# A graph network on one core: x W1 in plain float32 with its ordering work unlinked from the tiles, and the x tiles loaded by SP

### Which function is being tuned?

```python
h = x @ W                                  # first layer: 10000x512 times 512x256, float32
deg = segment_sum(w, dst); dinv = where(deg > 0, rsqrt(deg), 0)
out = segment_sum(h[src] * (dinv[src] * w * dinv[dst])[:, None], dst) + b
...
w = einsum('rb,bio->rio', att, basis)      # second layer: 2 relations, 30 bases of 512x512, twice
...                                        # then attention and a mean aggregation, layer norm after each
```

### Which lines change?

The three fp32r products of a tile become one plain float32 product (four matmuls instead of twelve), and VectorE has no part in a tile any more: ScalarE's copy of the turned tile is enough. VectorE's `tiles(n)` calls all go, and TensorE waits for the ordering operands after fixed numbers of tiles (34, 42, 48). Two more chunks are mixed ahead of the lookups, and the 32 chunks behind the lookups are spread over all 59 remaining tiles. SP issues the loads of x and the bases in the order in which TensorE uses them; POOL keeps W1, the stores of h and the small id arrays, whose store and broadcast are now two steps.

```diff
-MIX_D, MIX_PLACE = 5, 10
+MIX_D, MIX_S, MIX_PLACE = 5, 10, 12
+TILES_BY = {"D": 34, "S": 42, "ids": 48}
...
-        xT_hi, xT_lo = sb("xT1_hi", [128, 2, DM], F32R), sb("xT1_lo", [128, 2, DM], F32R)
-        W1_hi, W1_lo = sb("W1_hi", [128, 4, DH], F32R), sb("W1_lo", [128, 4, DH], F32R)
+        xT, W1_sb = sb("xT1", [128, 2, DM]), sb("W1_sb", [128, 4, DH])
...
-            return min(2 * CHUNKS, MIX_PLACE + ET // 2 + (2 * (c + 1 - ET // 2) + 2) // 3)
+            return MIX_PLACE + ET // 2 + (c + 1 - ET // 2) * (2 * CHUNKS - MIX_PLACE - ET // 2) // (NODE_STEPS - ET // 2)
...
-            def take_low(c):
-
-                dve.wait_ge(x_high, c + 1)
-                nc.vector.tensor_tensor(xT_lo[:, c % 2, :], ps_xT[:, :], xT_hi[:, c % 2, :].bitcast(F32), ALU.subtract).then_inc(x_split, 1)
...
-            def take_high(c):
+            def keep_x(c):
                 act.wait_ge(x_turned, c + 1)
                 if c >= 2:
                     act.wait_ge(h_done, c - 1)
-                nc.scalar.activation(xT_hi[:, c % 2, :], ps_xT[:, :], ACT.Copy).then_inc(x_high, 1)
+                nc.scalar.activation(xT[:, c % 2, :], ps_xT[:, :], ACT.Copy).then_inc(x_kept, 1)
...
             for c in range(NODE_STEPS):
-                if c >= 2:
-                    scale_h(c - 2)
-                take_high(c)
+                keep_x(c)
+                if c >= 1:
+                    scale_h(c - 1)
...
-                if c < NODE_STEPS:
-                    load_x(c)
                 store_h(c - 4)
-                if c == tiles_at["transposed"] + 2:
+                if c == TILES_BY["ids"] + 4:
+                    store_ids()
+                if c == TILES_BY["ids"] + 6:
                     spread_ids()
...
                 for k in range(DM // 128):
-                    cut = slice(k * 128, (k + 1) * 128)
-                    nc.tensor.matmul(ps_h[:, 0:DH], xT_hi[:, c % 2, cut], W1_hi[:, k, :], start=k == 0, stop=False)
-                    nc.tensor.matmul(ps_h[:, 0:DH], xT_hi[:, c % 2, cut], W1_lo[:, k, :], start=False, stop=False)
-                    last = nc.tensor.matmul(ps_h[:, 0:DH], xT_lo[:, c % 2, cut], W1_hi[:, k, :], start=False, stop=k == 3)
+                    last = nc.tensor.matmul(ps_h[:, 0:DH], xT[:, c % 2, k * 128:(k + 1) * 128], W1_sb[:, k, :],
+                                            start=k == 0, stop=k == DM // 128 - 1)
...
             for d in "DS":
-                tiles_until(tiles_at["ordering operands " + d])
+                tiles_until(TILES_BY[d])
                 pe.wait_ge(dve_steps, mark["ordering operands " + d])
...
+            def load_x(c):
+                if c >= NODE_STEPS:
+                    return
+                if c >= 4:
+                    sp.wait_ge(x_turned, c - 3)
+                sp.dma_start(x_tiles[:, c % 4, :], rows_of(x, c)).then_inc(x_loaded[c % 4], 16)
...
+            for k in range(MIX_S - 1, MIX_PLACE + 2):
+                load_bases(k)
+            for c in range(NODE_STEPS):
+                load_x(c + 4)
+                for k in range(mixes_by(c - 1), mixes_by(c)):
+                    load_bases(k + 2)
```

More of the change, by code:

```diff
@@ L159, in prepare @@
         stored, flags_loaded = sem("prep_stored"), sem("flags_loaded")
-        W1_loaded, W1_high = sem("W1_loaded"), sem("W1_high")
+        W1_loaded = sem("W1_loaded")
         x_loaded = [sem(f"x_loaded{s}") for s in range(4)]
         h_stored = [sem(f"h_stored{s}") for s in range(4)]
-        x_turned, x_high, x_split, h_done, h_scaled = (sem(n) for n in ("x_turned", "x_high", "x_split", "h_done", "h_scaled"))
-        mark, tiles_at = {}, {}
+        x_turned, x_kept, h_done, h_scaled = (sem(n) for n in ("x_turned", "x_kept", "h_done", "h_scaled"))
+        mark = {}
         def mixes_by(c):
@@ L169, in mixes_by, with rows_of @@
                 return MIX_PLACE + c + 1
-            return min(2 * CHUNKS, MIX_PLACE + ET // 2 + (2 * (c + 1 - ET // 2) + 2) // 3)
+            return MIX_PLACE + ET // 2 + (c + 1 - ET // 2) * (2 * CHUNKS - MIX_PLACE - ET // 2) // (NODE_STEPS - ET // 2)
         RAW, COUNT_D, WEIGHED, COUNT_S, PREFIX, SHIFTED, ORDER_D, ORDER_S, TURNED = range(1, 10)
+        def rows_of(array, c):
+            return array[N - 128:N, :] if c == 0 else array[128 * (c - 1):128 * c, :]
         block = ctx.enter_context(nc.Block())
@@ L298, in _ @@
             mark["node tables"] = link(nc.vector.tensor_tensor(node_f[:, 2, :], node_f[:, 2, :], node_f[:, 3, :], ALU.mult))
-            dve.wait_ge(W1_high, 1)
-            mark["W1 split"] = link(nc.vector.tensor_tensor(W1_lo[:, :, :], h_tiles[:, :, :], W1_hi[:, :, :].bitcast(F32), ALU.subtract))
             dve.wait_ge(pe_steps, SHIFTED)
@@ L326, in pick @@
                         accum_out=found[d][:, t:t + 1]).then_inc(lookup_read, 1)
-            at = [0]
             for t in range(ET):
@@ L333, in _ @@
                     pick(t - 1)
-                    tiles(t % 2)
             pick(ET - 1)
@@ L342, in _ @@
                     edge[:, n, :].unsqueeze(2).broadcast_to([EP, ET, EP]), ALU.is_equal))
-                tiles(1)
                 link(nc.vector.tensor_tensor(same[:, :, :], same[:, :, :],
                                              earlier[0:EP, 0:EP].unsqueeze(1).broadcast_to([EP, ET, EP]), ALU.mult))
-                tiles(1)
                 link(nc.vector.reduce_sum(in_tile[d][:, :], same[:, :, :], AX.X))
-                tiles(1)
             for d in "DS":
@@ L378, in _ @@
                             w_part[:, m, :].unsqueeze(2).broadcast_to([EP, ET, S_TILES]), ALU.mult))
-                mark["ordering operands " + d], tiles_at["ordering operands " + d] = step, at[0]
-                tiles(1)
-            tiles(2)
+                mark["ordering operands " + d] = step
             for d in "DS":
@@ L388, in _ @@
                     sorted_f[d][:, 0:values, :], source[:, 0:values * S_TILES].rearrange("p (a c) -> p a c", a=values)))
-                tiles_at["sorted " + d] = at[0]
                 count = tag[d].tiles
@@ L399, in _ @@
             mark["transposed"] = link(nc.vector.tensor_copy(idsT["S"][:, :], ps_run[0:S_TILES, 128:256]))
-            tiles_at["transposed"] = at[0]
-            tiles(1)
             ids = sorted_f["S"][:, 0, 0:S_TILES]
@@ L410, in _ @@
             link(nc.vector.tensor_tensor(P.scatter[:, :], end_row[:, :], trash[:, :], ALU.add))
-            tiles(3)
             dve.wait_ge(flags_loaded, 32)
@@ L416, in _ @@
                 ids = ids_f[d]
-                tiles(1)
                 link(nc.vector.tensor_tensor(tag[d].same_run[:, 0:m], ids[:, 1:m + 1], ids[:, 0:m], ALU.is_equal))
                 link(nc.vector.memset(tag[d].same_run[:, m:m + 1], 0.0))
-            tiles(NODE_STEPS - at[0])
         @block.scalar
@@ L464, in _ @@
                 keep_mix(k)
-                if k == MIX_PLACE - 2:
-                    act.wait_ge(W1_loaded, 16)
-                    nc.scalar.activation(W1_hi[:, :, :], h_tiles[:, :, :], ACT.Copy).then_inc(W1_high, 1)
             act.wait_ge(dve_steps, mark["node columns"])
             for c in range(NODE_STEPS):
-                if c >= 2:
-                    scale_h(c - 2)
-                take_high(c)
+                keep_x(c)
+                if c >= 1:
+                    scale_h(c - 1)
                 for k in range(mixes_by(c - 1), mixes_by(c)):
                     keep_mix(k)
-            for c in range(NODE_STEPS - 2, NODE_STEPS):
-                scale_h(c)
+            scale_h(NODE_STEPS - 1)
             for slot in range(2):
@@ L491, in _ @@
                                     base=0, pattern=[[-1, 128]], channel_multiplier=1).then_inc(pool_made, 1)
[L493 to L499, removed]
             def store_h(c):
@@ L503, in store_h, with store_ids @@
                 pool.dma_start(rows_of(h_rows, c), h_tiles[:, c % 4, :]).then_inc(h_stored[c % 4], 16)
-            def spread_ids():
+            def store_ids():
                 pool.wait_ge(dve_steps, mark["transposed"])
@@ L511, in spread_ids @@
                     pool.dma_start(seg_dram[d][0:1].rearrange("(a n) -> a n", a=1), minus7[:, :]).then_inc(stored, 16)
+            def spread_ids():
                 pool.wait_ge(stored, 4 * 16)
@@ L519, in _ @@
             pool.wait_ge(dve_steps, mark["lookup one-hots S"])
-            for c in range(4):
-                load_x(c)
-            pool.dma_start(h_tiles[:, :, :], W1.rearrange("(k p) n -> p k n", p=128)).then_inc(W1_loaded, 16)
+            pool.dma_start(W1_sb[:, :, :], W1.rearrange("(k p) n -> p k n", p=128)).then_inc(W1_loaded, 16)
             for c in range(4, NODE_STEPS + 4):
-                if c < NODE_STEPS:
-                    load_x(c)
                 store_h(c - 4)
-                if c == tiles_at["transposed"] + 2:
+                if c == TILES_BY["ids"] + 4:
+                    store_ids()
+                if c == TILES_BY["ids"] + 6:
                     spread_ids()
@@ L546, in turn @@
                 if c:
```

(43 more changed lines are left out.)

### What does the profiler show before the change?

One profiled execution on the slowest core, in us unless ns is written; L12 is line 12 of the kernel. 1 busy time (PEld: TensorE's weight loads), 2 busy tenths in 40 slices (PEclk: granted clock), 3 DMA queues, 4 the chain that ended last, 5 costly groups with the idle time before them and its releaser, 6 DMA issues. The chain is left out here.

```text
span 3015.5 us, 48301 instructions
## 1 busy us (share of the span) xinstructions
PE 2261.7 (75%) x11650; PEld 1784.1 (59%) x11650; DVE 1962.1 (65%) x4350; ACT 1185.9 (39%) x2202; POOL 1152.6 (38%) x1338
## 2 busy tenths in 40 slices
PE   5676567601799998989979979999808900499998
PEld 2355455300488886867768868888606700387886
DVE  7457221467677776868756654444598977666887
ACT  0222123401577776545545541111102233335776
POOL 3111122566655553767711122222000067433665
PEclk9797789555699999999989989999958955699999
DMA  7896787676566665787867762222104489645887
GB/s 217 205 249 170 221 232 195 201 219 198 176 201 200 202 198 190 145 143 144 143 221 245 244 223 87 90 85 83 38 0 133 136 314 353 241 164 192 276 267 228
DMA packets 278610, 562.98 MB, mean 187 GB/s; under 512 B 41862, under 2 KB 84490, under 8 KB 270202
## 3 DMA queue, kind: packets, MB, share of 16 engines
q1 hardware_dynamic: 210714, 398.06, 41.9%
q0 software_dynamic: 63152, 158.25, 21.0%
q10 hardware_dynamic: 4656, 5.64, 0.7%
HBM read 395.21 MB, written 193.51 MB: 195 GB/s over the span
## 5 line engine op out<-in xcount | busy, mean ns | idle before, releaser
L1231 PE MATMUL pM<-w_hi,xT_hi 128*128 128x512 f32 (+1 forms) x1766 | 739.4, 419 | 2.6 <-DVE xT_lo L1531 1.9
L1234 PE MATMUL pM<-w_hi,xT_lo 128*128 128x512 f32 (+1 forms) x1766 | 697.8, 395 | 0.0
L1233 PE MATMUL pM<-w_lo,xT_hi 128*128 128x512 f32 (+1 forms) x1766 | 696.2, 394 | 0.0
L1124 POOL DMA_INDIRECT rows<-rows_r,last_D x316 | 343.3, 1086 | 429.9 <-DMA rows_r<-rows 341.4
L1234 PEld LDWEIGHTS pM<-w_hi,xT_lo 128*128 128x128 f32 x1766 | 334.8, 190 | 79.6
L1231 PEld LDWEIGHTS pM<-w_hi,xT_hi 128*128 128x128 f32 x1766 | 336.0, 190 | 63.2 <-DVE xT_lo L1531 4.1
L1233 PEld LDWEIGHTS pM<-w_lo,xT_hi 128*128 128x128 f32 x1766 | 337.3, 191 | 58.1
L1194 POOL TENSOR_TENSOR rstd<-ve,half 128x1 f32<-128x1 f32 x316 | 206.6, 654 | 351.5 <-DVE ve L1628 350.3
L1219 PE MATMUL pT<-ident,rows 128*128 128x128 f32 x1112 | 164.5, 278 | 233.7 <-DMA rows<-rows_x,gather_D 186.9
L1462 ACT ACTIVATE rows<-y,nb,rstd 128x512 f32<-128x512 f32 x316 | 254.4, 806 | 122.4 <-DMA rows_x<-rows 63.4
L1219 PEld LDWEIGHTS pT<-ident,rows 128*128 128x128 f32 x1112 | 137.6, 143 | 266.8 <-issue 235.0
(11 more groups left out here) (295 smaller groups left out, 4456.3 us busy)
## 6 DMA issues: line engine op xcount, KB each, us to landing
rows<-rows_x SPq DMA_DIRECT2D x316, 256.0 KB, 3.8
bases<-in_L_gnn_basis_dram SPq DMA_DIRECT2D x64, 960.0 KB, 9.4
rows_x<-rows SPq DMA_DIRECT2D x237, 256.0 KB
rows_r<-rows SPq DMA_DIRECT2D x80, 256.0 KB
low_bc<-in_x_dram POOLq DMA_DIRECT2D x79, 256.0 KB, 7.5
rows<-in_x_dram SPq DMA_DIRECT2D x79, 256.0 KB, 2.8
rows_a<-rows SPq DMA_DIRECT2D x79, 256.0 KB, 2.7
rows<-rows_a SPq DMA_DIRECT2D x79, 256.0 KB, 2.7
```

Of the source, the lines that this page charges most:

```text
L1124: pool.indirect_dma_start(out=tile[:, ring.slot(p, step), 0:width], out_offset=None, in_=source, in_offset=bass.IndirectOffsetOnAxis(ap=ta ...
L1231: nc.tensor.matmul(dst[:, 0:width], hi[:, at], high_w(k), start=begin and k == 0, stop=False, skip_group_check=not begin)
L1233: nc.tensor.matmul(dst[:, 0:width], hi[:, at], low_w(k), start=False, stop=False, skip_group_check=not begin)
L1234: last = nc.tensor.matmul(dst[:, 0:width], lo[:, at], high_w(k), start=False, stop=k == k_tiles - 1, skip_group_check=not begin)
```

### How fast was the old version?

| what | value |
|---|---|
| time, median of 3 runs (lowest to highest) | 3014.91 us (3013.62 to 3019.57) |
| the profiled execution: its time; its span | 3017.31 us; 3015.5 us |
| TensorE, VectorE, ScalarE, POOL busy | 75%, 65%, 39%, 38% of the span |
| mean granted clock of TensorE | 0.864 |
| DMA over the whole span | 562.98 MB, mean 187 GB/s |
| loads of the bases, `bases<-in_L_gnn_basis_dram` | x64, 960.0 KB, 9.4 us to landing |
| loads of x in prepare, `low_bc<-in_x_dram` | x79, 256.0 KB, 7.5 us to landing |

### What happened to the run time?

New time over old: 0.9827, so faster.

The changed kernel takes 2962.72 us (median of 4 runs, 2958.64 to 2969.13) where the kernel before took 3014.64 (4 runs, 3013.62 to 3019.57): a ratio of 0.9827 with a 95% interval of 0.9806 to 0.9847, or 52 us less. The forecast was 2989 with a range down to 2970, so the direction was right and the gain was nearly twice as large.

What follows compares the result with a forecast made beforehand. Behind the lookups prepare was taken as DMA-held, with TensorE's limit nearly meeting it: about 258 us against 283, with 5 us earlier, a gain of 25 to 30 us less a few for bubbles, giving 2989 us, range 2970 to 3006.

Steps and rivals of the forecast that it cites:

- about 258 us where it took 283: Prepare behind the lookups: 59 tiles about 230 us plus two ordering passes 28 us, against 283 us before.
- The 5 us added for the lead: Two chunks moved ahead of the lookups, where DMA had room, were to add about 5 us of gain.
- TensorE's own work (3.8 us) or its DMA (3.9 us): Per tile with half a chunk: TensorE 3.8 us at mean clock 0.9, DMA 3.9 us for 0.96 MB at 247 GB/s.
- VectorE freed, stops later, chunks spread: Behind the lookups in prepare: these three effects were to open most of the 53 us of unused DMA time.
- Prepare is held by its DMA wherever bases are being loaded: Prepare behind the lookups: DMA taken as the limit, 93% busy at 243 GB/s from 400 to 486 us.
- The 53 us of unused DMA time: In prepare, 41 us from 235 to 345 plus 12 us from 486 to 518: the most an even order could return.
- about 12 us of unused DMA for the tail: From 486 to 518 us, after the last chunk, DMA was only 62% busy, leaving 12 us unused.
- the wait for x behind the id broadcast: TensorE's 23.35 us wait in prepare was to return little, being filled with traffic that stays.
- TensorE's longer product, 0.5 us a tile: Each tile in prepare: four plain float32 products at 2.0 us against some 1.5 us for twelve matmuls.
- The way to the other side, TensorE at half clock: Longer float32 products halve TensorE's clock, a tile takes over 5 us, about 3035 us in all; chance of slower 0.06.

### Why was the prediction wrong?

Main cause of the measured outcome. The kernel gained 52 us, all but 3 of them in prepare. A tile's hand-over between TensorE and ScalarE no longer holds TensorE up, and the order of TensorE's program could then keep the DMA full. The part of the diff that frees the hand-over is ScalarE's loop. It now scales tile c-1 ahead of the copy and the four stores of a mixed chunk, and not tile c-2 behind them. With that order alone put back in the changed kernel it took 3002.56 us, 42 us (give or take 7) more than with it, and the dense product's wait for the scaled tile rose from 2.9 to 53.6 us (45.8 us in the kernel before). That order does not give the gain alone. All four combinations below have the plain float32 product. They differ in ScalarE's order and in the rest of the change taken as one group: the later stops, the spread chunks, two more chunks ahead of the lookups, and the loads of x on SP (ratio to the kernel before).

| | the rest as before | the rest as changed |
|---|---|---|
| scaling behind the chunk | 1.0029 | 0.9965 |
| scaling ahead of it | 0.9960 | 0.9827 |

The scaling gives 21 us in the left column and the rest 19 us in the upper row; both together give 61 us. So with either limit left in place, the other's removal is worth about a third of that: each limit hides behind the other.

Point by point:

- **The sum: "about 258 us where it took 283".** This step of the sum failed, by its base. The forecast was 2989 us, range 2970 to 3006. It priced 59 tiles (230 us) and two ordering passes (28 us) at 258 us, and held that against the 283 us from 235 to 518 us of the kernel before. But the first of the 59 tiles starts at 216.4 us there and the last product ends at 522.0: that is 306 us, 23 more. In the changed kernel the same work runs from 218.7 to 470.3 us, 252 us, so the price of 258 was only 6 us too high. The 5 us added for the lead do not show at the start, where the first of these tiles comes 2 us later. Measured, that is 306 less 252 less 2, or 52 us. With the right base the forecast's own terms would have given 258 against 306 and 5 more, 53 us.
- **No term for a hand-over between TensorE and ScalarE.** That 53 would have been luck. The 258 us take a tile at TensorE's own work (3.8 us) or its DMA (3.9 us), as if no engine waited for another. What the change does was listed as VectorE freed, stops later, chunks spread; ScalarE's changed loop, a few lines of the diff, was left out. With ScalarE's old order the changed kernel needs 289 us for the same tiles, not 252, and gains only some 11 us in all. The median of that run, 3002.56 us, lies inside the forecast range (2970 to 3006), but by luck: for such a kernel the wait that was put at nothing and the base that was too short are errors of opposite sign.
- **"Prepare is held by its DMA wherever bases are being loaded", from a DMA 93% busy at 243 GB/s.** This premise failed and hid the wait. A busy share of 0.93 was read as the limit without asking what TensorE waited for. From 400 to 486 us of the kernel before it waited 1.4 us for bases and 18.1 us for ScalarE's scaling; behind the lookups as a whole, 1.4 and 45.8 us. From 400 to 466 us the kernel before moved 237 GB/s and the changed one 271, so this stage had room too. The 53 us of unused DMA time, called the most that an even order could return, were nevertheless not exceeded in sum.
- **VectorE's part.** Taking it out of the tiles, with the plain product alone, made the kernel 9 us slower (3022.74 us, ratio 1.0029). With the scaling moved too, it helps: the scaling moved alone gave 3006.95 us (0.9990, not clear of none), with TensorE waiting 33.8 us for VectorE's low part; both together gave 3003.82 us (0.9960), 9 us (give or take 5) better. The same product costs 9 us in one order and saves 9 in the other.
- **Spreading the chunks and mixing two ahead of the lookups.** The mechanism was right. With the chunks as before the changed kernel took 2979.5 us (18 us more), with two less ahead of the lookups 2978.32 (14 us more); the forecast had about 12 us of unused DMA for the tail and 5 us for the lead. Stops put back cost 7 us, loads of x put back on POOL 7 us, each with an interval that reaches to none. That the wait for x behind the id broadcast is worth little was right.
- **TensorE's longer product, 0.5 us a tile.** Too large by a factor of two: from the dense product's start to the next turn 1.73 us at full clock against 1.51, or 0.22 us. The estimate does not follow from its row either: 1.16 us for 237 columns at half clock, halved and scaled to 256, is 0.63 us and not 0.5, or 2.5 us for four products.
- **The way to the other side, TensorE at half clock.** It did not come: the granted clock rose from 0.82 to 0.90 in the window from 219 to 466 us, where TensorE was busy 207 us and not 163.

Left open: how the 40 us (give or take 7) between the kernel with only the plain product and ScalarE's order, and the whole change, split exactly. The four parts taken out of the changed kernel one at a time sum to 46 us, each with an uncertainty of 8. The whole change with the old product of three was not run, so what the plain product is worth there is not known.

### What carries over to other kernels?

A DMA that is 93% busy need not be the limit: look at which wait ends last on the engine that consumes the data, and call a stage DMA-bound only if that engine waits for the loads. When a new length is priced for some pieces of work, take the old length over the same pieces, from the first one's start to the last one's end. In a strictly ordered engine, place the short step on which the next product hangs ahead of the bulk work and the DMA issues of the same round; read every engine's loop in a diff, also the short ones. Where one limit can hide behind another, test a part in both directions, added to the old kernel and taken out of the new one: added alone, ScalarE's order gave 3 us, not clear of none; taken out, it cost 42.

### What did the runs show of the hardware?

The plain float32 product takes 15% longer than three fp32r products of the same shape. 128x512 by 512x256 took eight matmul instructions and 1.73 us, against twelve and 1.51 us, both at a full granted clock.

A DMA share near one stands for different rates in one program. In the lookups of the changed kernel 0.97 moved 247 GB/s, in the stretch with the id broadcast 0.99 moved 291, and with tiles and chunks alone 0.98 moved 271:

```profile
105.00:220.00 115.00, 84.77 (x638) 58.26 (x639) 51.24 (x239) 32.86 (x59) 10.36 (x19) 0.97 0.97 247
...
362.00:400.00 38.00, 20.40 (x89) 12.53 (x85) 11.37 (x4) 7.11 (x13) 2.45 (x6) 0.73 0.99 291
400.00:466.00 66.00, 58.51 (x323) 39.86 (x320) 0.00 (x0) 26.46 (x50) 10.71 (x20) 0.97 0.98 271
```

Why the rates differ was not tested.
